# A selective scan whose D term closes the sums in PSUM as a diagonal matmul, with stores from SP and six of sixteen drive products on GpSimd

**Trace summary.** The page is one execution under the profiler, slowest core; times in us unless marked ns, Lnnn a source line. Parts: engine busy times, 40 slices in busy tenths (PEclk is TensorE's granted clock), DMA queues, the critical chain, the costliest instruction groups (busy, mean ns, idle before and its releaser), DMA issues. The chain is left out here.

```text
span 5371.9 us, 88804 instructions
## 1 busy us (share of the span) xinstructions
PE 4266.8 (79%) x24208; PEld 1340.5 (25%) x24208; DVE 3966.8 (74%) x4656; ACT 3048.6 (57%) x6198; POOL 1879.9 (35%) x1858
## 2 busy tenths in 40 slices
PE   5856677777777775986579999999999999999657
PEld 1223111111111122434422222222222222222222
DVE  2458799999999932654498888888888888887124
ACT  2457455555555545120048777777777777787434
POOL 0022799999999921011002121111121121121131
PEclk9988566666666687995579999999999999999888
DMA  5356211111111021024412222222222222221342
GB/s 113 86 156 236 61 42 42 41 32 37 41 42 41 29 77 44 21 57 121 137 33 51 50 50 50 50 44 43 43 50 50 50 50 49 45 48 29 91 119 54
DMA packets 209174, 336.83 MB, mean 63 GB/s; under 512 B 77010, under 2 KB 164988, under 8 KB 207996
## 3 DMA queue, kind: packets, MB, share of 16 engines
q1 hardware_dynamic: 148664, 237.91, 18.4%
q0 software_dynamic: 51680, 88.47, 6.1%
q10 hardware_dynamic: 8420, 5.42, 0.4%
HBM read 212.96 MB, written 117.76 MB: 62 GB/s over the span
## 5 line engine op out<-in xcount | busy, mean ns | idle before, releaser
L1832 DVE TENSOR_REDUCE sb_att_pm<-att_ps_m 128x2 f32<-128x784 f32 (+10 forms) x1920 | 1873.3, 1026 | 384.5 <-PE att_ps_m L1791 327.4
L1814 ACT ACTIVATE sb_att_prob<-att_ps_s 128x448 f32<-128x448 f32 (+5 forms) x3744 | 1701.1, 535 | 593.3 <-PE att_ps_s L1762 512.0
L1857 POOL DMA_DIRECT2D mid_att<-sb_att_o x896 | 448.1, 501 | 2141.4 <-ACT sb_att_o L1821 2013.5
L1762 PE MATMUL att_ps_s<-sb_att_qb,sb_att_kb 64*128 64x448 bf16 (+5 forms) x3744 | 926.2, 355 | 135.8 <-issue 56.7
L1777 PE MATMUL att_ps_o<-sb_att_prob,sb_att_vh 128*32 128x448 f32 (+5 forms) x7488 | 1003.4, 542 | 0.0
L914 DVE TENSOR_TENSOR_SCAN sb_scan_h<-scan_ps_dt,sb_scan_last,sb_scan_drive 128x448 f32<-128x448 f32 x896 | 963.7, 1131 | 0.0
L946 POOL TENSOR_TENSOR sb_scan_ch<-sb_scan_h,sb_scan_mid 128x896 f32<-128x896 f32 x448 | 921.1, 2078 | 8.3 <-DVE sb_scan_h L914 7.7
L878 ACT ACTIVATE scan_ps_dt<-scan_ps_dt,sb_scan_a_neg 128x448 f32<-128x448 f32 x896 | 506.6, 604 | 587.6 <-PE scan_ps_dt L852 587.6
L1791 PE MATMUL att_ps_m<-sb_att_kb,sb_att_qb 64*128 64x392 bf16 (+10 forms) x3840 | 621.6, 353 | 145.0 <-DVE sb_att_pm L1832 83.6
L1762 PEld LDWEIGHTS att_ps_s<-sb_att_qb,sb_att_kb 64*128 64x128 bf16 x3744 | 275.9, 93 | 982.4 <-ACT sb_att_prob L1814 870.8
L852 PE MATMUL scan_ps_dt<-sb_scan_dtq,sb_scan_sel 96*128 96x448 bf16 x896 | 364.0, 503 | 193.6 <-DVE sb_scan_h L914 193.6
(11 more groups left out here) (260 smaller groups left out, 3847.6 us busy)
## 6 DMA issues: line engine op xcount, KB each, us to landing
sb_att_qb<-mid_q_rows SPq DMA_DIRECT2D x768, 49.0 KB
sb_scan_mid<-mid_mamba SPq DMA_DIRECT2D x28, 896.0 KB
mid_mamba<-sb_inp_res POOLq DMA_DIRECT2D x28, 672.0 KB, 6.2
mid_dt_parts<-sb_inp_parts POOLq DMA_DIRECT2D x28, 672.0 KB, 6.4
sb_att_kb<-mid_k_rows SPq DMA_DIRECT2D x128, 147.0 KB
mid_att<-sb_att_o POOLq DMA_DIRECT2D x896, 15.8 KB
sb_norm_o<-mid_att SPq DMA_DIRECT2D x84, 168.0 KB
mid_vals<-sb_qk_v SPq DMA_DIRECT2D x4, 3200.0 KB
```

Source lines behind the costliest of these rows:

```text
L1762: mult = pe.matmul(ps_s[s][:, live:CH], kb2[rows, p, k0:k0 + KT], qb2[rows, p, q0 + live:q0 + CH], start=True, stop=lo >= hi)
L1814: act.activation(prob[:, s, kt % 4, live:CH], ps_s[slot(p, tile, NT, NS)[0]][:, live:CH], ACT.Exp).then_inc(exps.sem, 1)
L1832: dve.tensor_reduce(pm[:, h, t, 2 * k:2 * k + 2], ps_m[s][:, :, 0:w], AX_X, ALU.max).then_inc(max_read.sem, 1)
L1857: pool.dma_start(A["att"][bass.ds(n * 4 + k, 1), :, c * CH:c * CH + CH].rearrange("g r t -> (g r) t"), o4[32 * k:32 * k + HD + 1, bank, :] ...
```

**Old kernel.**

- median of 3 runs: 5376.9 us (5375.57 to 5382.34)
- the profiled execution's own time: 5373.53 us
- its span in the trace: 5371.9 us
- granted TensorE clock, mean of the span: 0.835
- VectorE busy in the span: 3966.8 us (74%)
- TensorE busy: 4266.8 us (79%)
- GpSimd busy: 1879.9 us (35%)
- first and last product that closes a chunk of the scan: 634.0 and 1898.7 us

**Task.**

```python
def selective_scan(u, dt, A, Bm, Cm, D):
    dA = jnp.exp(dt[..., None] * A)
    dBu = dt[..., None] * Bm[:, :, None, :] * u[..., None]

    def step(h, inp):
        dA_t, dBu_t = inp
        h = dA_t * h + dBu_t
        return (h, h)
    h0 = jnp.zeros((u.shape[0], E, D_STATE), u.dtype)
    _, hs = jax.lax.scan(step, h0, (dA.transpose(1, 0, 2, 3), dBu.transpose(1, 0, 2, 3)))
    y = jnp.einsum('lben,bln->ble', hs, Cm)
    return y + u * D
...
            y = selective_scan(u, dt, A, Bm, Cm, Dp)
            y = y * jax.nn.silu(z)
            return y @ out_proj_w.T
```

**Change tried.**

`Dp` is passed as a diagonal matrix of 128 by 128, and a matmul of it with the row u closes the accumulation in `ps_y`; VectorE's `scalar_tensor_tensor` and the wait behind it are gone. SP issues the store of a chunk ahead of the loads that follow it, in place of GpSimd, and the loads are written out in another order of loops. `POOL_PAIRS` has six entries of sixteen, at 1, 4, 6, 9, 12, 14.

```diff
--- before.py
+++ after.py
@@ -749,7 +749,7 @@
                 pool.wait_ge(res_out[i], 32 * NJ)
 
 
-POOL_PAIRS = (1, 4, 7, 10, 13)
+POOL_PAIRS = (1, 4, 6, 9, 12, 14)
 
 
 def selective_scan(nc, sems, A):
@@ -757,7 +757,7 @@
     G = E // DT_RANK
     PER, GP = B * G // 2, G // 2
     NDT, NDR, NH, NC = 4, 8, 16, 16
-    DT_LAG, SCAN_LAG, CH_LAG, KEEP_LAG, Y_LAG, END_LAG, STORE_LAG = 2, 3, 4, 4, 6, 9, 11
+    DT_LAG, SCAN_LAG, CH_LAG, KEEP_LAG, Y_LAG, END_LAG = 2, 3, 4, 4, 6, 9
     by_pool = [u % GP in POOL_PAIRS for u in range(PER)]
     kind = [sum(by_pool[v] == by_pool[u] for v in range(u)) for u in range(PER)]
     n_pool = sum(by_pool)
@@ -767,7 +767,7 @@
         m = Place(nc, "scan", ctx, sems)
         sel = m.sb("sel", [96, 8, 128], BF16)
         ysel = m.sb("ysel", [128, 8, 32])
-        a_neg, dp = m.sb("a_neg", [128, G]), m.sb("dp", [E, 1])
+        a_neg, dp = m.sb("a_neg", [128, G]), m.sb("dp", [E, E])
         dtq, duq = m.sb("dtq", [96, 2, 4, CH], BF16), m.sb("duq", [96, 2, 4, CH], BF16)
         mid = m.sb("mid", [E, 2, DTP_ROW, CH])
         last = m.sb("last", [128, B * G])
@@ -785,7 +785,7 @@
         dt_mm, du_mm, decays = m.done("dt_mm", NDT), m.done("du_mm"), m.done("decays")
         driven, spread, pooled = m.done("driven"), m.done("spread"), m.done("pooled")
         scans, weighted, y_mm = m.done("scans", NH), m.done("weighted", NH // 2), m.done("y_mm", NC // 4)
-        kept, y_done, steps = m.done("kept", PER), m.done("y_done"), m.sem("steps")
+        kept, y_done = m.done("kept", PER), m.done("y_done")
         block = ctx.enter_context(nc.Block())
 
         def both(a):
@@ -803,16 +803,31 @@
         def _(sp):
             for t, a in ((sel, "c_sel"), (ysel, "c_ysel"), (a_neg, "A_log"), (dp, "Dp")):
                 sp.dma_start(t[:], A[a]).then_inc(w_in, 16)
-            with sp.Fori(0, NJ) as j:
+
+            def load(j, b):
+                p, cols = b % 2, bass.ds(j * CH + b * L, CH)
+                for i in range(3):
+                    for t, v in ((dtq, 0), (duq, 1)):
+                        sp.dma_start(t[32 * i:32 * i + 32, p, :, :],
+                                     A["dt_parts"][:, v, i, :].rearrange("(q r) t -> r q t", r=32)[:, :, cols]).then_inc(c_in[p], 16)
+                sp.dma_start(mid[:, p, :, :], A["mamba"][:, 0:DTP_ROW, cols]).then_inc(c_in[p], 16)
+
+            def store(j, b):
+                y_done.wait(sp, j * B + b)
+                sp.dma_start(A["yz"][:, bass.ds(j * CH + b * L, CH)], yz[:, b % 2, :]).then_inc(out[b % 2], 16)
+
+            load(0, 0)
+            load(0, 1)
+            with sp.Fori(0, NJ - 1) as j:
                 for b in range(B):
-                    p, n = b % 2, j * B + b
-                    cols = bass.ds(j * CH + b * L, CH)
-                    y_done.wait_free(sp, n)
-                    for i in range(3):
-                        for t, v in ((dtq, 0), (duq, 1)):
-                            sp.dma_start(t[32 * i:32 * i + 32, p, :, :],
-                                         A["dt_parts"][:, v, i, :].rearrange("(q r) t -> r q t", r=32)[:, :, cols]).then_inc(c_in[p], 16)
-                    sp.dma_start(mid[:, p, :, :], A["mamba"][:, 0:DTP_ROW, cols]).then_inc(c_in[p], 16)
+                    store(j, b)
+                    load(j + b // 2, (b + 2) % B)
+            for b in range(B):
+                store(NJ - 1, b)
+                if b < 2:
+                    load(NJ - 1, b + 2)
+            for p in range(2):
+                sp.wait_ge(out[p], 16 * 2 * NJ)
 
         @block.tensor
         def _(pe):
@@ -841,7 +856,9 @@
                     for i in range(2 * u - 2, 2 * u + 2):
                         q, r = divmod(order_of[i % G], 8)
                         mult = pe.matmul(ps_y[p][32 * q:32 * q + 32, 0:CH], ysel[:, r, :], ch[:, i % NC, :],
-                                         start=r == 0, stop=r == 7, tile_position=(0, 32 * q))
+                                         start=r == 0, stop=False, tile_position=(0, 32 * q))
+                    if u % GP == GP - 1:
+                        mult = pe.matmul(ps_y[p][:, 0:CH], dp[:], mid[:, p, U_ROW, :], start=False, stop=True)
                     mult.then_inc(y_mm.sem, 1)
                 if item(DT_LAG):
                     j, u = item(DT_LAG)
@@ -888,7 +905,6 @@
                 d.start(dve)
             dve.memset(last[:], 0.0).then_inc(cleared, 1)
             dve.wait_ge(w_in, 64)
-            order = Order(dve, steps, 1)
             for item in flow(dve, NJ, PER, END_LAG):
                 if item(0):
                     j, u = item(0)
@@ -917,18 +933,15 @@
                     j, u = item(END_LAG)
                     b = u // GP
                     p = b % 2
-                    order.at(j * B + b)
                     y_mm.wait(dve, j * (PER // 2) + u // 2)
-                    y1 = ps_y[p][:, 0:CH]
-                    order(dve.scalar_tensor_tensor(y1, mid[:, p, U_ROW, :], dp[:], y1, ALU.mult, ALU.add))
                     dve.wait_ge(out[p], (j * 2 + b // 2) * 16)
-                    dve.tensor_tensor(yz[:, p, :], y1, mid[:, p, SZ_ROW, :], ALU.mult).then_inc(y_done.sem, 1)
+                    dve.tensor_tensor(yz[:, p, :], ps_y[p][:, 0:CH], mid[:, p, SZ_ROW, :], ALU.mult).then_inc(y_done.sem, 1)
 
         @block.gpsimd
         def _(pool):
             weighted.start(pool)
             pooled.start(pool)
-            for item in flow(pool, NJ, PER, STORE_LAG):
+            for item in flow(pool, NJ, PER, CH_LAG):
                 if item(0) and by_pool[item(0)[1]]:
                     j, u = item(0)
                     b = u // GP
@@ -945,13 +958,6 @@
                     s, c = 2 * u % NH, 2 * u % NC
                     pool.tensor_tensor(ch[:, c:c + 2, :], h[:, s:s + 2, :], both(mid[:, u // GP % 2, C_ROW, :]),
                                        ALU.mult).then_inc(weighted.sem, 1)
-                if item(STORE_LAG) and item(STORE_LAG)[1] % GP == GP - 1:
-                    j, u = item(STORE_LAG)
-                    b = u // GP
-                    y_done.wait(pool, j * B + b)
-                    pool.dma_start(A["yz"][:, bass.ds(j * CH + b * L, CH)], yz[:, b % 2, :]).then_inc(out[b % 2], 16)
-            for p in range(2):
-                pool.wait_ge(out[p], 16 * 2 * NJ)
 
 
 NU = T // CH // 2
@@ -2343,7 +2349,7 @@
         "ssm_conv_b": col(att("ssm_conv_b")), "xp_dt": xp[:DT_RANK],
         "xp_b": np.tile(xp[DT_RANK:DT_RANK + N_STATE].T, (1, 4)), "xp_c": np.tile(xp[DT_RANK + N_STATE:].T, (1, 4)),
         "dt_proj_w": att("dt_proj_w").T, "dt_proj_b": col(att("dt_proj_b")),
-        "A_log": att("A_log").reshape(E // 4, 128).T, "Dp": col(att("Dp")), "out_proj_w": att("out_proj_w").T,
+        "A_log": att("A_log").reshape(E // 4, 128).T, "Dp": np.diag(att("Dp")), "out_proj_w": att("out_proj_w").T,
         "mlp_w1": wide(att("mlp_w1").T, C, 0), "mlp_b1": col(att("mlp_b1")), "mlp_w2": wide(att("mlp_w2").T, 0, C),
         "mlp_b2": col(att("mlp_b2")), "moe_W1": wide(moe("W1"), C, 0), "moe_b1": col(moe("b1")), "moe_Wg": wide(moe("Wg"), 0, 32 - N_EXP),
         "moe_bg": col(np.tile(np.pad(moe("bg"), (0, 32 - N_EXP)), 4)), "moe_Wd": moe("Wd").transpose(1, 0, 2).reshape(HID, N_EXP * C),
```

**Forecast.** VectorE was taken to bound the scan stage; 1.88 us less per chunk, partly taken back by TensorE, net 1.0 us over 28 chunks: 5377 - 28 = 5349 us, 8 times in 10 between 5330 and 5369.

**Outcome.** Run time went down by 0.64%.

The changed kernel takes 5343.16 us (5340.88 to 5347.95, 4 runs) against 5377.95 us (5375.57 to 5382.34, 4 runs) for the kernel before, both on the same chip: ratio 0.9936, 95% interval 0.9922 to 0.995. That is 34.8 us less, and faster by more than 0.2%. The two profiled executions took 5373.53 and 5344.03 us, 29.5 us apart; what follows explains those.

The account below looks back on a forecast made before the run.

Parts of the forecast that it names:

- VectorE as the bound: Scan stage: VectorE was taken to bound the kernel, busy for 176.5 of 180 us, at 47.4 us a chunk.
- net 1.0: Scan stage: gain per chunk after TensorE takes back a part; 28 us in all over 28 chunks.
- The work that left VectorE: Each scan chunk: one drive product, 1.09 us, and the D term, 0.79 us, leave VectorE; together 1.88 us.
- TensorE was to give back 0.5 to 1 us per chunk behind the diagonal: Scan stage: the diagonal's matmul stands ahead of pair 3's decay matmuls, so VectorE waits there 0.5 to 1 us per chunk.
- a mean clock of 0.64: TensorE in the scan stage was taken to work at about 0.64 of its clock.
- The estimate for the matmul, 1.0 to 1.7 us: TensorE: the diagonal's fp32 matmul over 448 columns, estimated at 1.0 to 1.7 us; four narrow ones took 1.72 us.
- The further tenths: Scan stage: VectorE waits some tenths of a us more per chunk where GpSimd's pairs stand two apart.
- The reason given for its place: Diagonal stands between pairs 4 and 6, both on GpSimd; VectorE passes those steps without a drive product, 2.2 us each.
- GpSimd was said to be loaded just as much as VectorE: Each scan chunk: GpSimd's 16 products with C and 6 drives are 45.4 us, just as much as VectorE's 45.5.
- ScalarE's sixth copy and the store's issue from SP: Scan stage: both were claimed to be off the path; no size was given.
- The strongest way to the other side: GpSimd and TensorE's chain lag, VectorE waits 1.9 us or more per chunk: 5377 us or some 5385; within 0.2% had 0.15.

**Why the prediction was right, and where its steps were off.**

**The main cause.** The kernel got faster because VectorE, which was busy for 98% of the scan stage, lost work: one drive product in each chunk of 16 pairs went to GpSimd, and the D term to TensorE. The product is most of it. With only the six GpSimd pairs put into the kernel before, it took 5351.4 us, ratio 0.9955, about 24 of the 35 us; a chunk (mean of 26 in the trace) fell from 47.42 to 46.30 us. With only the D term and the store moved it took 5368.36 us, ratio 0.9981, about 10 us, and the chunk fell to 46.93 us. All three give 46.21 us. In the traces they add up to less than their sum (1.21 us against 1.12 + 0.49); the ratios, with intervals of 0.0014 either side, do not resolve that. Once the six pairs are there, the D term's move alone, with the store left on GpSimd, brought nothing: 46.42 us, ratio 0.996.

**The forecast** was 5349 us from 5377, 28 us less; measured were 34.8 us by the medians and 29.5 between the profiled executions. It had VectorE as the bound, 1.88 us leaving it per chunk, TensorE giving about 0.9 back, and net 1.0. The sign and order of these held; the sizes came out as 1.75, 0.53 and 1.21 us. Both terms were too large, by 0.13 and about 0.35 us, and these errors took each other up in part. That the total came so near the traces' 29.5 us is partly luck: the forecast multiplied 1.0 us by 28 chunks, where 26 intervals brought 31.5 us and the last one, at the end of the stage, gave back 2.1.

**The work that left VectorE, said to be 1.88 us, was about 1.75.** With the diagonal left out as well, so that only what VectorE lost remains, a chunk took 45.68 us, 1.75 less than before. A drive product was priced by its duration, 1.09 us. In the run with the pairs alone VectorE's busy time fell by 0.99 us, since the next instruction starts before the last one is reported ended: a drive product at 1021.92 us of the changed kernel is followed by the scan at 1022.93. The `scalar_tensor_tensor` was priced by the 0.79 us from its start to that of the product behind it in one chunk; the mean of 26 is 0.77. About 0.1 us of these were a wait for its own result, which counts as idle; so the busy time of VectorE fell by 1.62 us only.

**TensorE was to give back 0.5 to 1 us per chunk behind the diagonal: right in mechanism, at the low end in size.** The wait came as described, at the scans of pair 3, but in 14 of 26 chunks only and 0.5 to 0.9 us long: 11.2 us in 1200. With the diagonal left out (and the D term with it) the ratio was 0.9911 against 0.9936, 13 us less, and the chunk 0.53 us less. The forecast took TensorE at a mean clock of 0.64; in the trace a diagonal runs at one of two levels. In the 14 chunks with the wait it ran wholly or mostly at the low one and took 1.62 to 1.86 us, in the 12 without it at the full one and took 1.02 us, once 1.15. The estimate for the matmul, 1.0 to 1.7 us, holds the mean of 1.47 (38.1 us over 26) but not the 1.86 us of the chunks in which it cost something. The further tenths that were expected where GpSimd's pairs stand two apart do not show without the diagonal: with the six pairs alone VectorE waited 2.3 us of 1200 for TensorE's spreads, before 5.8.

**The reason given for its place failed.** The forecast laid the wait to the two GpSimd pairs 4 and 6 around the diagonal, which leave VectorE no drive product to pass the time with. With the pair moved from 6 to 7 the kernel took 5344.22 us, ratio 0.9938, as good as unchanged: VectorE's drive product of pair 6 then waited itself, 0.68 us in one chunk, for a spread of dt*u behind the same matmul, and VectorE's waits for TensorE's chain came to 19.8 us against 19.6. It is TensorE's queue that is late, and both of VectorE's inputs come from it.

**GpSimd was said to be loaded just as much as VectorE, 45.4 us a chunk; that held (44.9 measured), and it mattered more than the forecast allowed.** It is busy for 1165.85 of 1200 us. With its store of 0.58 us a chunk given back, the kernel took 5354.98 us, ratio 0.996: 13 us by the ratios, 5.5 by the chunks of the traces, where idle time of 34 us was at hand to take 15. Yet VectorE is never seen waiting for GpSimd. A path through TensorE is there: its matmuls over the products with C wait for GpSimd (54.3 us of 1200, before 12.9), and the spreads that VectorE needs stand behind them. The Trainium skill, "TensorE: Matmul & The Clock Gate", Step-by-step: what each phase is for, says that only weight loads are pulled ahead and that matmuls stay in program order. This trace agrees: the spread of dt at 1029.17 us starts as the sums ahead of it end, though its bank had been free since about 1028.3 us, when the first two of the scans begun at 1026.15 us were through. VectorE's drive product behind it then waited 0.55 us.

With the sums, and the closing product with them, issued two steps later, the ten waits of this kind over 0.5 us were gone, and the kernel took 5325.86 us, ratio 0.9894. How much of that is this path's is not shown. The ratio is 0.0042 below the changed kernel's, some 23 us, but from another chip. In the traces the chunk fell by 0.26 us, of which 0.11 come from the closing product's new place in VectorE's order; and VectorE's idle time fell only from 31.3 to 29.2 us of 1200, since its waits behind the diagonal grew from 11.2 to 14.4.

**ScalarE's sixth copy and the store's issue from SP were said to be off the path.** For the copy that is doubtful: GpSimd waited 33.5 us of 1200 for ScalarE's copies, before 2.0. No run prices it. The store's issue from SP was not tested apart from taking it off GpSimd.

**The strongest way to the other side**, GpSimd and TensorE lagging so much that all is given back, was at work with about 0.5 of the 1.9 us per chunk that it needed.

**Left open.** How much of the store's 13 us is real beside the 5.5 of the traces, and what the later sums bring on one and the same chip. The loads' new order of loops was not run alone. A diagonal matmul at the head of a chunk's sums, where TensorE might do it while it waits for GpSimd, was not tried; nor was a kernel without the diagonal and with the later sums.

**What to carry to other kernels.**

When a bounding engine hands work to two others, add up the work of each after the change: here VectorE and GpSimd came out at 45.0 and 44.9 us of a 46.2 us chunk, and from there on a queue between them, TensorE's, has a say in how much of the gain arrives. Look in that queue for an instruction that waits on the slower partner and stands ahead of what the bounding engine needs; a greater lag of such consumers cost two constants here and took the ratio from 0.9936 to 0.9894, though on another chip and not by this path alone. Price an instruction that goes by the time from its start to the next start, not by its duration. Do not price a TensorE instruction by the mean clock where the clock changes between two levels: the diagonal cost VectorE nothing at the full one and 0.5 to 0.9 us at the low one. A wait that changes its name when the schedule is shifted, without getting shorter, belongs to the producer and not to the place.

**What the runs showed of the hardware.**

The fp32 matmul of 128 by 128 with 448 columns took 1.86 us where the granted clock was 0.50 and 1.02 us where it was 1.00; as the mean of 26 it took 1.47 us. Four narrow ones side by side in the four column groups took 1.72 and 0.96 us. So the full-width one costs little more than the four together, 6 to 8%, but its weight loads are longer: 0.50 us at 1086.60 us, against 0.20 for the eight of the sums.

GpSimd's products of 896 elements by 128 partitions took 2079 and 2082 ns on average in the changed kernel and 2078 and 2073 before, with VectorE busy for 97 and 98% of the time. The last one of the stage, beside an idle VectorE, took 2063 ns in the changed kernel and 2068 before. So what VectorE did here slowed GpSimd by under 1%. The Trainium skill, "GPSIMD Engine Reference", Elementwise — side-by-side cycle accounting, has about 2.6 cycles per element at 1.2 GHz for two inputs. By it, as an estimate, 896 elements are 1.94 us; the trace has 2.08.

TensorE's granted clock in the window of 1200 us was 0.64 before, 0.66 after, and 0.71 with the later sums (on another chip). With them its busy time fell from 933.0 to 900.0 us of 1200 for slightly more matmuls (3400 records against 3378).
